# A state-space layer on eight cores: the term from earlier tokens is formed as (C x B) x channel values instead of through a carried state

## The chip, the cores and the metric

The program runs on all 8 cores of one Trainium2 chip. The cores don't exchange anything: core c computes the 128 output tokens from 128·c on, and reads all weights itself. The metric is the device time of the slowest core in microseconds (us); lower is better. A core has five engines that run their own instruction streams and wait for each other by semaphores: TensorE (PE in the rows; PEld is its loading of stationary operands), VectorE (DVE), ScalarE (ACT), GpSimd (POOL) and SyncE (SP, which issues the DMAs here).

## What is computed

One state-space layer (128 heads of 64 channels, 8 groups of 16 heads, state size 128) with residual and layer norm, then a small gated feed-forward layer with integer weights. The part that matters here, cut from the reference:

```python
proj = h @ in_proj_w.T                              # gate, hid, B, C, dt
hBC = silu(causal_conv(hBC, conv_w, conv_b))        # four taps along the tokens
hc = hid * softplus(dt + dt_bias)                   # per head, in chunks of 128 tokens
A_cs = cumsum(A * dt)                               # within a chunk
M = einsum('bcihn,bcjhn->bcijh', C, B) * exp(segsum(A))
Y_diag = einsum('bcijh,bcjhp->bcihp', M, hc)        # from the same chunk
states = einsum('bclhn,bhcl,bclhp->bchpn', B, exp(A_cs[-1] - A_cs), hc)
Y_off = einsum('bclhn,bchpn,bhcl->bclhp', C, prev_states, exp(A_cs))   # from earlier chunks
y = (Y_diag + Y_off + D * hid) * silu(gate)         # then a norm per group, out_proj
```

## The kernel before

Each core receives its own 128 tokens behind all earlier ones, padded with empty tokens in front to 1024 tokens, that is 8 chunks of 128. Only the last chunk (own) is output; the seven earlier ones (`PRE`) matter only through the prefix term `Y_off`.

The main loop runs over 72 tiles of 128 projected channels: for each of 8 groups one B tile and then eight tiles of hidden channels. Tile k goes through the engines in stages, and every engine's loop over k lists its work in a fixed order, with lags (`hid_at(k, 3)` is the hidden tile 3 tiles back). Per tile, TensorE projects 1024 tokens in two halves (`project(k, 0)`, `project(k, 1)`, 12 products each, since each operand is split into a high and a low part and three of the four products are taken: `three_passes`), ScalarE applies the first convolution tap (`first_tap`) and later SiLU, VectorE the three others (`taps`), and TensorE turns the tile from channels x tokens to tokens x channels (`turn`). VectorE's `hidden(m)` multiplies the turned hidden tile by the token weights (decay to the start of the own chunk, dt), ScalarE and GpSimd split it into `hs_hi` and `hs_lo`.

Between the projection halves, TensorE runs small jobs on two PSUM banks, `misc_bank`, which alternate over the list `MISC_JOBS`: a job waits until the job two places ahead of it in the list has been read out of its bank. The jobs are listed by `mid_jobs(k)`, `end_jobs(k)` and, behind the loop, `LAST_JOBS`. A "pair" p is two hidden tiles (256 channels), a "half" h is four (512 channels, 8 heads); H1 = 14 and H2 = 15 are the last halves.

The prefix term goes in four steps before the change. `turn` of a B tile transposes its seven earlier chunks, ScalarE's `b_high` and VectorE's `b_low` split them into `b_hi`, `b_lo`. Job "state" p (`prefix_state`) multiplies them with the split hidden pair, 21 products of 256 columns, and leaves a state of 128 x 256. ScalarE's `state_out(p)` copies it to SBUF. Job "off" h (`from_state`, TensorE) multiplies C of the own tokens with the state of a half, in full fp32 and 512 columns wide; VectorE's `from_state(h)` scales the result by the decay into `y_off`. GpSimd's `gated(h)` then adds `y_off` to y and multiplies by the gate; for the last half VectorE does it.

Other jobs: "c" projects C of a group (`c_feat` after its taps and SiLU), "dec" the decays within the chunk (read out by ScalarE's `decays`, then multiplied with C·B in VectorE's `mixes`), "diag" the term of the own chunk (read out by VectorE's `within_chunk`), "gate", "yt" (transposes y, read out by `high_part` and `low_part`) and "out".

Of the kernel before, what the change touches and what calls it, by code (L numbers as in the profile page):

```python
# [25 lines left out]
P = 128  # L26
# [86 lines left out]
def mid_jobs(k):  # L113

    jobs = [("turn", k - 2 if k > 3 else 0)] * (k >= 3) + [("yt", h) for h in yt_at(k, 1)]
    jobs += [("state", p) for p in pair_at(k, 5) if p % 4 != 1]
    return jobs + [("gate", h) for h in half_at(k, 4)]


def end_jobs(k):  # L120

    jobs = [("turn", 1)] * (k == 3)
    jobs += [("diag", h) for h in half_at(k, 4)] + [("state", p) for p in pair_at(k, 4) if p % 4 == 1]
    jobs += [("c", g) for g in b_at(k, 0)] + [("off", h) for h in half_at(k, 5)]
    for h in dec_at(k):
# [7 lines left out]
LAST_JOBS = [("turn", N_TILES - 2), ("dec", 2 * H2), ("dec", 2 * H2 + 1), ("off", H1), ("state", PAIRS - 2), ("turn", N_TILES - 1),  # L133
             ("gate", H2), ("yt", H1), ("state", PAIRS - 1), ("diag", H2), ("off", H2), ("out", H1), ("yt", H2), ("out", H2)]
# [6 lines left out]
def build(nc, x, valid, norm_w, in_w, params, dt_bias, a_log, d_heads, out_w, w_ffn, s_ffn, s_down, out):  # L141
    cs_parts = nc.dram_tensor("cs_parts", (PARTS, HEADS, P), BF16).ap()

    with ExitStack() as ctx:
# [53 lines left out]
        b_hi = sb("b_hi", [P, 2, PRE, STATE], F32R)  # L198
        b_lo = sb("b_lo", [P, 2, PRE, STATE], F32R)
        state = sb("state", [P, HALF_CH])  # L200
# [28 lines left out]
        s_down_b = state[:, :]  # L229
# [77 lines left out]
        bhi_ready = sem("bhi_ready")  # L307
        blo_ready = sem("blo_ready")
# [4 lines left out]
        state_done = sem("state_done")  # L313
        state_ready = sem("state_ready")
# [12 lines left out]
        off_done = sem("off_done")  # L327
# [48 lines left out]
        def out_parts(t):  # L376
# [6 lines left out]
            return flat(b_hi[:, (GROUPS - 2) % 2, 0:4, :]), flat(b_lo[:, (GROUPS - 2) % 2, 0:4, :])  # L383
# [13 lines left out]
        def _(sp):  # L397
# [84 lines left out]
            sp.dma_start(s_cols[:, :], s_ffn).then_inc(scales_loaded, 16)  # L482
            sp.wait_ge(gate_done, HALVES)
            for i in range(F_IN_H):
                sp.dma_start(f_raw[:, i, :, :], w_ffn[i]).then_inc(f_loaded[i], 16)
            sp.wait_ge(state_done, PAIRS)
            for i in range(F_IN_H, I_TILES):
                sp.dma_start(f_raw[:, i, :, :], w_ffn[i]).then_inc(f_loaded[i], 16)
            sp.wait_ge(off_done, HALVES)
            sp.dma_start(s_down_b, s_down.partition_broadcast(P)).then_inc(s_down_loaded, 16)  # L490
# [6 lines left out]
        def _(pool):  # L497
# [66 lines left out]
            def hidden_lo(m):  # L564
                p = m // 2
                pool.wait_ge(hshi_ready, m + 1)
                if p >= 2:
                    pool.wait_ge(state_done, p - 1)
# [9 lines left out]
            def gated(h):  # L578
                pool.wait_ge(diag_ready, h + 1)
                pool.wait_ge(off_ready, h + 1)  # L580
# [67 lines left out]
        def _(act):  # L648
# [73 lines left out]
            def c_first_tap(g):  # L722
                act.wait_ge(c_done, g + 1)
                if g >= 2:
                    act.wait_ge(off_done, 2 * (g - 1))
# [8 lines left out]
            def b_high(g):  # L734
                act.wait_ge(turn_done, g * GROUP_TILES + 1)
                if g >= 2:
                    act.wait_ge(state_done, 4 * (g - 1))
                nc.scalar.activation(flat(b_hi[:, g % 2, 0:4, :]), turn_bank[0][:, :], ACT.Copy)
# [777 lines left out]
```

## Time and profile before

| | |
|---|---|
| time, median of 3 runs | 793.54 us (792.34 to 796.7) |
| profiled execution, span of the slowest core | 790.4 us (cores: 785.3 to 790.4) |
| TensorE busy | 760.4 us, 96% of the span |
| VectorE, ScalarE, GpSimd busy | 68%, 60%, 58% |
| granted TensorE clock, mean of each core | 0.988 to 0.993 of full speed |
| HBM traffic | 84 GB/s over the span |

For the profiled execution the span is shown, from the first to the last instruction; it is 3.1 us shorter than the median of the timed runs. Busy shares are averages over a start, a long loop and an end that have different limits, so they have to be read by stage.

### The profile page before, as it was taken

Reading aid. Unit: us, or ns where it says so; the run is one execution under the profiler, and the core shown is the slowest. Engines: PE = TensorE matmul, PEld = TensorE weight load, DVE = VectorE, ACT = ScalarE, POOL = GpSimd, SP = SyncE. Lnnn points to the kernel's source line nnn. Section 1 sums busy time; section 2 is a strip of 40 time slices with the busy share of each in tenths; the row PEclk is TensorE's granted clock in tenths of the full one; section 3 lists DMA queues with packets and bytes.
Section 4 is the critical chain, followed back from the end, with each engine's and each line's share of the span. In section 5 each row is a group of like instructions: output and inputs, shape, how many; then the busy total and the mean of one; then the engine's idle time right before and its main releaser. Section 6 shows DMA issues by size and latency. Waiting matters only on the chain.

```text
span 790.3 us, 12123 instructions; the slowest of 8 cores (785.3 to 790.4 us)
## 1 busy us (share of the span) xinstructions
PE 760.4 (96%) x4366; PEld 645.3 (82%) x4382; DVE 537.3 (68%) x769; ACT 476.8 (60%) x726; POOL 456.3 (58%) x331
## 2 busy tenths in 40 slices
PE   5999999999999999999999999999999999996896
PEld 5777888888888888888888888888888888785784
DVE  2798766676766877586847776686757776578533
ACT  4867567574848466565748565666658474746440
POOL 4543857585746666584838666484748565557300
PEclk9999999999999999999999999999999999999899
DMA  6402033223242114023232214213222323015920
GB/s 169 157 18 74 23 84 103 72 81 94 52 124 81 57 38 148 27 80 94 81 94 81 67 34 141 52 55 94 86 89 80 84 58 113 27 35 152 304 97 13
DMA packets 35002, 67.52 MB, mean 85 GB/s; under 512 B 5096, under 2 KB 5480, under 8 KB 34944
## 3 DMA queue, kind: packets, MB, share of 16 engines
q1 hardware_dynamic: 34944, 66.76, 28.6%
q8 instruction: 35, 0.57, 0.3%
q14 instruction: 23, 0.19, 0.1%
HBM read 66.38 MB, written 0.36 MB: 84 GB/s over the span
## 4 chain that ended last, share of the span: by engine, by line
PE 82%; DVE 7%; issue 6%; ACT 2%; DMA 2%; SPq 1%; POOL 0%; POOLq 0%; DVEq 0%; ACTq 0%
PE proj L1218 47%; PE misc L1218 15%; PE turn L1330 7%; PE misc L1360 4%; DVE conv L958 2%; PE misc L1382 2%; PE misc L1384 2%; PE misc L1383 2%; PE misc L1367 2%; DMA w_raw<-in_w 2%; DVE mix L1055 1%; PE misc L1373 1%; PE misc L1307 1%; PE misc L1351 1%; DVE e_t L948 0%
## 5 line engine op out<-in xcount | busy, mean ns | idle before, releaser
L958 DVE SCALAR_TENSOR_TENSOR conv<-proj,par,conv 128x1023 f32<-128x1023 f32 (+2 forms) x216 | 276.6, 1281 | 137.0 <-ACT conv L714 131.8
L1218 PE MATMUL proj<-h_hi,w_hi 128*128 128x512 f32 x584 | 243.0, 416 | 1.8 <-DVE h_lo L934 1.4
L1218 PE MATMUL proj<-h_hi,w_lo 128*128 128x512 f32 x584 | 230.7, 395 | 0.0
L1218 PE MATMUL proj<-h_lo,w_hi 128*128 128x512 f32 x584 | 230.6, 395 | 0.0
L541 POOL TENSOR_TENSOR w_lo<-w_raw,w_hi 128x512 fp32r<-128x512 f32 x72 | 94.6, 1314 | 215.6 <-ACT w_hi L665 215.5
L714 ACT ACTIVATE conv<-proj,par 128x1024 f32<-128x1024 f32 x72 | 86.9, 1206 | 108.0 <-PE proj L1218 108.0
L570 POOL TENSOR_TENSOR hs_lo<-hs_f,hs_hi 128x896 fp32r<-128x896 f32 x63 | 134.9, 2141 | 9.3 <-ACT hs_hi L748 8.6
L1218 PEld LDWEIGHTS proj<-h_hi,w_hi 128*128 128x128 f32 x584 | 109.7, 188 | 28.8 <-issue 4.2
L1218 PEld LDWEIGHTS proj<-h_hi,w_lo 128*128 128x128 f32 x584 | 109.6, 188 | 26.5
L1218 PEld LDWEIGHTS proj<-h_lo,w_hi 128*128 128x128 f32 x584 | 109.9, 188 | 25.0 <-issue 3.4
L720 ACT ACTIVATE conv<-conv 128x1024 f32<-128x1024 f32 x72 | 76.3, 1060 | 68.0 <-DVE conv L958 67.3
L1041 DVE TENSOR_TENSOR hs_f<-turn,weight 128x512 f32<-128x512 f32 (+1 forms) x128 | 73.5, 616 | 29.3 <-PE turn L1330 28.9
L576 POOL TENSOR_TENSOR g_lo<-g_raw,g_hi 128x512 fp32r<-128x512 f32 x62 | 86.3, 1414 | 0.8 <-ACT g_hi L771 0.8
L598 POOL TENSOR_TENSOR wo_lo<-wo_raw,wo_hi 128x512 fp32r<-128x512 f32 x60 | 77.3, 1309 | 3.1 <-ACT wo_hi L806 2.4
L1330 PEld LDWEIGHTS turn<-ident,conv 128*128 128x128 f32 x568 | 66.3, 141 | 12.7 <-issue 1.9
L1330 PE MATMUL turn<-ident,conv 128*128 128x128 f32 x568 | 73.8, 273 | 2.5 <-ACT conv L720 1.4
L748 ACT ACTIVATE hs_hi<-hs_f 128x896 fp32r<-128x896 f32 x64 | 60.6, 947 | 19.3 <-DVE hid_dt L1047 19.3
L1218 PE MATMUL misc<-hs_hi,b_hi 128*128 128x256 f32 x224 | 66.7, 298 | 4.9 <-DVE hs_lo L1162 4.9
L1218 PE MATMUL misc<-hs_lo,b_hi 128*128 128x256 f32 x224 | 63.6, 284 | 0.0
L1218 PE MATMUL misc<-hs_hi,b_lo 128*128 128x256 f32 x224 | 63.6, 284 | 0.0
L1055 DVE SCALAR_TENSOR_TENSOR mix<-decay,cb 128x512 f32<-128x512 f32 x32 | 48.6, 1557 | 0.0
L1218 PEld LDWEIGHTS misc<-hs_hi,b_hi 128*128 128x128 f32 x224 | 43.1, 192 | 5.3 <-ACT gate L777 5.1
(181 smaller groups left out, 1138.3 us busy)
## 6 DMA issues: line engine op xcount, KB each, us to landing
w_raw<-in_w SPq DMA_DIRECT2D x72, 256.0 KB, 4.6
g_raw<-in_w SPq DMA_DIRECT2D x64, 256.0 KB, 4.2
wo_raw<-out_w SPq DMA_DIRECT2D x60, 256.0 KB, 2.8
f_raw<-w_ffn SPq DMA_DIRECT2D x11, 768.0 KB, 12.6
xs<-x SPq DMA_DIRECT2D x4, 512.0 KB, 7.9
w_c<-in_w SPq DMA_DIRECT2D x8, 256.0 KB, 4.5
w_raw<-out_w SPq DMA_DIRECT2D x4, 256.0 KB, 6.2
mix<-in_w SPq DMA_DIRECT2D x1, 256.0 KB, 10.8
```

Source lines behind the costliest of these rows:

```text
L541: nc.gpsimd.tensor_tensor(flat(w_lo[:, n % SPLIT_SLOTS, :, :]), w_raw[:, n % RAW_SLOTS, :], flat(w_hi[:, n % SPLIT_SLOTS, :, :]).bitcast(F ...
L570: nc.gpsimd.tensor_tensor(hs_lo[:, p % 2, :, part], hs_f[:, m % HS_SLOTS, :, :], hs_hi[:, p % 2, :, part].bitcast(F32), ALU.subtract).then ...
L576: nc.gpsimd.tensor_tensor(flat(g_lo[:, q, :, :]), flat(g_raw[:, q, :, :]), flat(g_hi[:, q, :, :]).bitcast(F32), ALU.subtract).then_inc(glo ...
L598: nc.gpsimd.tensor_tensor(lo, out_raw(t)[0], hi.bitcast(F32), ALU.subtract).then_inc(wolo_ready, 1)
L714: nc.scalar.activation(conv[:, k % CONV_SLOTS, :], proj[k % 2][:, :], ACT.Identity, scale=tap_col(g, ct, TAPS - 1), bias=bias_col(g, ct)). ...
L720: nc.scalar.activation(ct, ct, ACT.Silu).then_inc(silu_ready, 1)
L748: nc.scalar.activation(hs_hi[:, p % 2, :, m % 2 * P:m % 2 * P + P], hs_f[:, m % HS_SLOTS, :, :], ACT.Copy)\
L958: nc.vector.scalar_tensor_tensor(dst[:, back:], src[:, 0:TOKENS - back], tap_col(g, ct, TAPS - 1 - back), dst[:, back:], ALU.mult, ALU.add)\
L1041: nc.vector.tensor_tensor(per_head(hs_f[:, slot, c0:c1, :], True), src, wt, ALU.mult)
L1055: nc.vector.scalar_tensor_tensor(mix[:, i % 2, :].rearrange("p (h t) -> p h t", t=P), decay[:, i % 2, :].rearrange("p (h t) -> p h t", t=P ...
L1218: ins = nc.tensor.matmul(out_ap, lhs[a](i), rhs[b](i), start=j == 0, stop=j == len(products) - 1)
L1330: ins = nc.tensor.transpose(turn_bank[c // 4][:, c % 4 * P:c % 4 * P + P], src[:, c * P:c * P + P], ident[:, :])
```

## The change

The product of three matrices is taken in the other order. `turn` of a B tile no longer transposes the seven earlier chunks but multiplies each with `c_feat`, as it did before with the own chunk alone; the result, (C x B) of own tokens by earlier tokens, is split into `cb_hi` and `cb_lo` in place of `b_hi` and `b_lo` (same sizes). Job "prefix" p multiplies these with the split hidden pair, in the same 21 products, and its result is the prefix term itself. VectorE's `from_prefix(p)` scales it into half of `y_off`, once per pair and 256 columns wide. Gone are the job "off", ScalarE's `state_out`, and the tile `state`; `s_down`, which was loaded into that tile at the end, has a tile of its own and is loaded ahead of the feed-forward weights.

```diff
-    jobs += [("state", p) for p in pair_at(k, 5) if p % 4 != 1]
+    jobs += [("prefix", p) for p in pair_at(k, 5) if p % 4 != 1]
...
-    jobs += [("c", g) for g in b_at(k, 0)] + [("off", h) for h in half_at(k, 5)]
+    jobs += [("c", g) for g in b_at(k, 0)]
...
-LAST_JOBS = [("turn", N_TILES - 2), ("dec", 2 * H2), ("dec", 2 * H2 + 1), ("off", H1), ("state", PAIRS - 2), ("turn", N_TILES - 1),
-             ("gate", H2), ("yt", H1), ("state", PAIRS - 1), ("diag", H2), ("off", H2), ("out", H1), ("yt", H2), ("out", H2)]
+LAST_JOBS = [("turn", N_TILES - 2), ("dec", 2 * H2), ("dec", 2 * H2 + 1), ("prefix", PAIRS - 2), ("turn", N_TILES - 1),
+             ("gate", H2), ("yt", H1), ("prefix", PAIRS - 1), ("diag", H2), ("out", H1), ("yt", H2), ("out", H2)]
...
-                    taken = {"c": c_conv, "dec": dec_ready, "state": state_ready, "gate": gate_ready,
-                             "diag": diag_ready, "off": off_ready, "out": half_ready, "yt": ylo_ready}[was]
+                    taken = {"c": c_conv, "dec": dec_ready, "prefix": off_ready, "gate": gate_ready,
+                             "diag": diag_ready, "out": half_ready, "yt": ylo_ready}[was]
...
-                for c in range(PRE if is_b(k) else CHUNKS):
-                    ins = nc.tensor.transpose(turn_bank[c // 4][:, c % 4 * P:c % 4 * P + P], src[:, c * P:c * P + P], ident[:, :])
                 if is_b(k):
                     pe.wait_ge(c_ready, g + 1)
-                    ins = nc.tensor.matmul(turn_bank[1][:, (PRE - 4) * P:], src[:, OWN:], c_feat[:, g % 2, :], start=True, stop=True)
+                for c in range(CHUNKS):
+                    dst, chunk = turn_bank[c // 4][:, c % 4 * P:c % 4 * P + P], src[:, c * P:c * P + P]
+                    if is_b(k):
+                        ins = nc.tensor.matmul(dst, chunk, c_feat[:, g % 2, :], start=True, stop=True)
+                    else:
+                        ins = nc.tensor.transpose(dst, chunk, ident[:, :])
...
+            def from_prefix(p):
+                h, part = p // 2, slice(p % 2 * 256, p % 2 * 256 + 256)
+                dve.wait_ge(prefix_done, p + 1)
+                dve.wait_ge(ecs_ready, 1)
+                if h:
+                    dve.wait_ge(ysum_ready, h)
+                by_head = ecs[:, 4 * p:4 * p + 4].unsqueeze(2).to_broadcast([P, 4, HEAD_DIM])
+                src = misc_bank[MISC_JOBS.index(("prefix", p)) % 2]
+                nc.vector.tensor_tensor(y_off[:, part].rearrange("p (e d) -> p e d", e=4),
+                                        src[:, 0:256].rearrange("p (e d) -> p e d", e=4), by_head, ALU.mult).then_inc(off_ready, 1)
...
-                for h in half_at(k, 6):
-                    from_state(h)
...
+                for p in pair_at(k, 5):
+                    from_prefix(p)
                 for h in yt_at(k, 1):
                     low_part(h)
                 if k:
                     taps(k)
...
             hidden(N_HID - 2)
-            from_state(H1)
+            from_prefix(PAIRS - 3)
...
+            from_prefix(PAIRS - 2)
             low_part(H1)
+            from_prefix(PAIRS - 1)
             within_chunk(H2)
-            from_state(H2)
```

Three places of TensorE's program and one of VectorE's show how the instructions move. First TensorE at the turn of a B tile (the last group's), before and then after; `turn` is the bank pair written, `conv` the tile, and a full fp32 product is one row here but two instructions on the engine.

```order
L1218 MATMUL proj<-h_hi,w_lo 128x512
L1330 MATMUL turn<-ident,conv 128x128 [waits hs_ready,silu_ready]
L1330 MATMUL turn<-ident,conv 128x128 x6
L1333 MATMUL turn<-c_feat,conv 128x128 [waits c_ready]
L1218 MATMUL misc<-hs_hi,b_hi 128x256 [waits hslo_ready,blo_ready,dec_ready]
L1218 MATMUL misc<-hs_lo,b_hi 128x256
```

```order
L1204 MATMUL proj<-h_hi,w_lo 128x512
L1320 MATMUL turn<-c_feat,conv 128x128 [waits c_ready,hs_ready,silu_ready]
L1320 MATMUL turn<-c_feat,conv 128x128 x7
L1204 MATMUL misc<-hs_hi,cb_hi 128x256 [waits hslo_ready,cblo_ready,dec_ready]
L1204 MATMUL misc<-hs_lo,cb_hi 128x256
```

Seven transposes have become products with `c_feat`, and the wait for `c_feat` (`c_ready`) has moved from the eighth to the first. Next TensorE at the end of a group's B tile, where `w_c` is the weight of C and the row with `state` is a job "off".

```order
L1218 MATMUL proj<-h_hi,w_lo 128x512
L1307 MATMUL misc<-h_own,w_c 128x132 [waits c_loaded,diag_ready]
L1307 MATMUL misc<-h_own,w_c 128x132 x3
L1367 MATMUL misc<-state,c_feat 128x512 [waits state_ready]
L1218 MATMUL proj<-h_hi,w_hi 128x512 [waits conv_ready,wlo_ready]
```

```order
L1204 MATMUL proj<-h_hi,w_lo 128x512
L1293 MATMUL misc<-h_own,w_c 128x132 [waits c_loaded,diag_ready]
L1293 MATMUL misc<-h_own,w_c 128x132 x3
L1204 MATMUL proj<-h_hi,w_hi 128x512 [waits conv_ready,wlo_ready]
L1204 MATMUL proj<-h_lo,w_hi 128x512
```

The job is gone, and the next projection follows. Last TensorE behind the loop, from the end of the job "state" (now "prefix") 29 on; the two rows with `cs_flat` are jobs "dec" 30 and 31 of half H2.

```order
L1218 MATMUL misc<-hs_hi,b_lo 128x256
L1330 MATMUL turn<-ident,conv 128x128 [waits hs_ready,silu_ready]
L1330 MATMUL turn<-ident,conv 128x128 x7
L1351 MATMUL misc<-cs_flat,cs_rows 128x512 [waits flat_loaded,rows_loaded,diag_ready]
L1351 MATMUL misc<-cs_flat,cs_rows 128x512 [waits flat_loaded,rows_loaded,state_ready]
L1367 MATMUL misc<-state,c_feat 128x512 [waits state_ready,dec_ready]
L1218 MATMUL misc<-hs_hi,b_hi 128x256 [waits hslo_ready,blo_ready,dec_ready]
```

```order
L1204 MATMUL misc<-hs_hi,cb_lo 128x256
L1322 MATMUL turn<-ident,conv 128x128 [waits hs_ready,silu_ready]
L1322 MATMUL turn<-ident,conv 128x128 x7
L1340 MATMUL misc<-cs_flat,cs_rows 128x512 [waits flat_loaded,rows_loaded,diag_ready]
L1340 MATMUL misc<-cs_flat,cs_rows 128x512 [waits flat_loaded,rows_loaded,off_ready]
L1204 MATMUL misc<-hs_hi,cb_hi 128x256 [waits hslo_ready,cblo_ready,dec_ready]
```

Job "dec" 31 uses the bank of job 29 and waited for `state_ready` (ScalarE's `state_out`); now it waits for `off_ready` (VectorE's `from_prefix`). On VectorE, behind the loop and after the change, that instruction (the first `y_off` row) stands behind `hidden(62)`, and the next one behind the split of the last hidden tile:

```order
L1031 TENSOR_TENSOR hid_dt<-turn,weight 128x128
L1057 TENSOR_TENSOR y_off<-misc,ecs 128x256 [waits ysum_ready,ecs_ready,prefix_done]
L1141 TENSOR_TENSOR g_lo<-g_raw,g_hi 128x512 [waits ghi_ready] x2
L1039 SCALAR_TENSOR_TENSOR mix<-decay,cb 128x512 [waits dec_ready,diag_done,cb_ready]
L1039 SCALAR_TENSOR_TENSOR mix<-decay,cb 128x512 [waits dec_ready]
L1090 SCALAR_TENSOR_TENSOR acc<-out_half,cols,acc 128x512 [waits half_ready,rstd_ready]
L1025 TENSOR_TENSOR hs_f<-turn,weight 128x512 [waits yt_done,diag_done,sq_ready,hslo_ready,turn_done]
L1025 TENSOR_TENSOR hs_f<-turn,weight 128x384
L1029 TENSOR_TENSOR y<-turn,d_row 128x128
L1031 TENSOR_TENSOR hid_dt<-turn,weight 128x128
L1147 TENSOR_TENSOR hs_lo<-hs_f,hs_hi 128x7x128 [waits hshi_ready]
L1057 TENSOR_TENSOR y_off<-misc,ecs 128x256 [waits ysum_ready,ecs_ready,prefix_done]
```

Before, one `y_off` row of 512 columns stood at the first of these two places and none at the second.

## Rows read from the trace of the kernel before

**Rows 1.** The page's head: span of the profiled execution and of the cores.

```profile
span 790.3 us, 12123 instructions; the slowest of 8 cores (785.3 to 790.4 us)
```

**Rows 2.** Windows, the loop's stretch: length, TensorE busy, its clock, DMA share, GB/s.

```profile
58.68:712.70 654.02, 653.89 (x3761) 1.00 0.24 78
```

**Rows 3.** The chain that ended last, group 1: start us, length us, what.

```profile
108.74 0.90 PE misc L1307 x8
109.64 0.86 PE misc L1367 x2
110.50 2.81 PE proj L1218 x12
...
120.22 0.77 PE turn L1330 x7
120.99 0.22 PE turn L1333 x2
```

**Rows 4.** Timeline of the start: start us, us, instruction, idle before it and releaser.

```profile
55.45 0.49 ACT L739 ACTIVATE b_hi<-turn 128x384 fp32r<-128x384 f32 x1
57.19 0.69 DVE L1021 TENSOR_TENSOR b_lo<-turn,b_hi 128x512 fp32r<-128x512 f32 x1
58.68 1.06 PE L1330 MATMUL turn<-ident,conv 128*128 128x128 f32 x8 [0.97 <-DVE cb L1026]
```

**Rows 5.** Timeline of ScalarE in group 1: SiLU of C.

```profile
118.12 0.30 ACT L732 ACTIVATE c_feat<-c_feat 128x128 f32<-128x128 f32 x1
```

**Rows 6.** Timeline of VectorE in groups 3 and 4: taps, and one from_state.

```profile
351.07 3.90 DVE L958 SCALAR_TENSOR_TENSOR conv<-proj,par,conv 128x1023 f32<-128x1023 f32 x3
360.97 3.92 DVE L958 SCALAR_TENSOR_TENSOR conv<-proj,par,conv 128x1023 f32<-128x1023 f32 x3 [3.54 <-ACT conv L714]
...
389.37 3.92 DVE L958 SCALAR_TENSOR_TENSOR conv<-proj,par,conv 128x1023 f32<-128x1023 f32 x3 [2.04 <-ACT conv L714]
...
416.29 0.68 DVE L1072 TENSOR_TENSOR y_off<-misc,ecs 128x512 f32<-128x512 f32 x1
```

**Rows 7.** Timeline behind the loop, from the last decays to the last hidden tile.

```profile
714.40 1.08 ACT L763 ACTIVATE decay<-misc 128x512 f32<-128x512 f32 x2
715.38 2.19 ACT L771 ACTIVATE g_hi<-g_raw 128x512 fp32r<-128x512 f32 x4
715.95 0.28 DVE L1047 TENSOR_TENSOR hid_dt<-turn,weight 128x128 f32<-128x128 f32 x1
717.08 2.53 DVE L1156 TENSOR_TENSOR g_lo<-g_raw,g_hi 128x512 fp32r<-128x512 f32 x2 [0.17 <-ACT g_hi L771]
...
728.01 1.09 DVE L1162 TENSOR_TENSOR hs_lo<-hs_f,hs_hi 128x896 fp32r<-128x896 f32 x1 [1.02 <-ACT hs_hi L748]
```

**Rows 8.** Timeline behind the loop, from the last state product on.

```profile
728.88 1.14 ACT L786 ACTIVATE y_hi<-misc,par 128x128 fp32r<-128x128 f32 x4
729.25 0.55 PE L1218 MATMUL misc<-hs_hi,b_hi 128*128 128x256 f32 x1 [4.90 <-DVE hs_lo L1162]
729.88 0.65 ACT L795 ACTIVATE sq<-y 128x512 f32<-128x512 f32 x1
734.38 1.66 ACT L806 ACTIVATE w_hi<-w_raw 128x512 fp32r<-128x512 f32 x3
735.08 3.77 POOL L598 TENSOR_TENSOR w_lo<-w_raw,w_hi 128x512 fp32r<-128x512 f32 x3 [4.75 <-ACT w_hi L806]
737.72 1.67 DVE L1170 TENSOR_TENSOR y<-y,y_off 128x512 f32<-128x512 f32 x1
738.81 1.72 POOL L598 TENSOR_TENSOR b_lo<-w_raw,b_hi 128x512 fp32r<-128x512 f32 x1
739.43 1.65 DVE L1173 TENSOR_TENSOR y<-y,gate 128x512 f32<-128x512 f32 x1
741.22 0.63 PE L1373 MATMUL misc<-ident,y 128*128 128x128 f32 x4 [1.45 <-DVE y L1173]
```

**Rows 9.** Timeline of the feed-forward layer's end.

```profile
784.78 0.69 DVE L1206 TENSOR_TENSOR gate<-gate,acc 128x512 f32<-128x512 f32 x1
```

More of the change, by code:

```diff
@@ L122, in end_jobs @@
     jobs = [("turn", 1)] * (k == 3)
-    jobs += [("diag", h) for h in half_at(k, 4)] + [("state", p) for p in pair_at(k, 4) if p % 4 == 1]
-    jobs += [("c", g) for g in b_at(k, 0)] + [("off", h) for h in half_at(k, 5)]
+    jobs += [("diag", h) for h in half_at(k, 4)] + [("prefix", p) for p in pair_at(k, 4) if p % 4 == 1]
+    jobs += [("c", g) for g in b_at(k, 0)]
     for h in dec_at(k):
@@ L197, in build @@
         sums.close()
-        b_hi = sb("b_hi", [P, 2, PRE, STATE], F32R)
-        b_lo = sb("b_lo", [P, 2, PRE, STATE], F32R)
-        state = sb("state", [P, HALF_CH])
+        cb_hi = sb("cb_hi", [P, 2, PRE, P], F32R)
+        cb_lo = sb("cb_lo", [P, 2, PRE, P], F32R)
+        s_down_b = sb("s_down_b", [P, D_MODEL])
         cb = sb("cb", [P, 2, P])
@@ L306, in build @@
         turn_done = sem("turn_done")
[L307 to L308 removed]
+        cbhi_ready = sem("cbhi_ready")
+        cblo_ready = sem("cblo_ready")
         cb_ready = sem("cb_ready")
@@ L482, in _ @@
             sp.dma_start(s_cols[:, :], s_ffn).then_inc(scales_loaded, 16)
+            sp.dma_start(s_down_b[:, :], s_down.partition_broadcast(P)).then_inc(s_down_loaded, 16)
             sp.wait_ge(gate_done, HALVES)
@@ L844, in _ @@
                     gate_silu(h)
-                for p in pair_at(k, 5):
-                    state_out(p)
                 for h in yt_at(k, 1):
@@ L875, in _ @@
             split_out_hi(4 * H1 + 1)
-            state_out(PAIRS - 3)
             decays(H2)
@@ L880, in _ @@
             silu(N_TILES - 1)
-            state_out(PAIRS - 2)
             hidden_hi(N_HID - 2)
@@ L888, in _ @@
             square_sum(H1)
-            state_out(PAIRS - 1)
             for t in range(4 * H2, 4 * H2 + 4):
@@ L1362, in within_chunk @@
                 ins.then_inc(diag_done, 1)
-            def from_state(h):
-                dst = misc("off", h)
-                pe.wait_ge(state_ready, 2 * h + 2)
-                nc.tensor.matmul(dst[:, :], c_feat[:, h // 2 % 2, :], state[:, :], start=True, stop=True).then_inc(off_done, 1)
             def turn_y(h):
@@ L1391, in run @@
                     project_c(i)
-                elif kind == "state":
-                    prefix_state(i)
+                elif kind == "prefix":
+                    prefix(i)
                 elif kind == "dec":
@@ L1401, in run @@
                     within_chunk(i)
-                elif kind == "off":
-                    from_state(i)
                 elif kind == "out":
```

79 lines of the change are left out of this document (31 added, 48 removed).

## Prediction

> **What bounds the kernel now.** I read the page's head first, for the span that all sums are made against: 790.4 us on the slowest core, the other cores within 5 us of it [rows 1]. The median of the runs shown, 793.54 us, lies 3.1 us above this span; I carry that difference over unchanged and give the forecast on the runs' scale. Then I read the chain of waits, which shows three stages: a start up to 58.7 us in which the engines wait for each other in turn; a loop from 58.68 to 712.70 us in which the chain stays on TensorE; and an end of 78 us in which it goes from engine to engine. The windows view confirms the middle one: in 654.02 us of the loop TensorE is busy for 653.89 us, at a granted clock of 1.00 [rows 2], its upper level of 2.4 GHz. So in the loop a TensorE instruction removed or added moves the end by its own issue time, as long as the others keep up; and work of VectorE, ScalarE or GpSimd there costs nothing until TensorE waits for it. Behind the loop the opposite holds: there I follow the waits one by one in the timeline.
>
> The price of a TensorE instruction is the time by which it moves its successor. The chain of waits prints just that, whereas the mean busy time of a matmul overlaps with the next one.
>
> **The job "off" goes.** One costs 0.86 us as two instructions [rows 3]. Of the 16, halves 0 to 13 stand in the loop (a half is five tiles behind its last tile, and that of half 14 falls behind the loop): 14 x 0.86 = 12.0 us less on TensorE.
>
> **The turn of a B tile grows.** Before it is seven transposes of 0.77 us together and one product with `c_feat` of 0.22 us (two instructions), 0.99 us [rows 3]. After, it is eight such products. The trace has this very product, chunk as stationary operand and `c_feat` moving: 8 x 0.22 = 1.76 us. Four products in a row with four different stationary operands take 0.90 us at 132 columns, 0.225 us each [rows 3], so loading them stays hidden: 1.80 us. I take 1.78, that is 0.79 us more per group. Seven of the eight stand in the loop: 5.5 us more.
>
> The first one stands in the start, ahead of the chain. There ScalarE's copies of the turned B end at 55.94 us, and VectorE begins the split of them at 57.19 us, because it is held by its own work until then; only at 58.68 us does TensorE go on [rows 4]. A turn that ends 0.8 us later ends the copies at 56.7 us, still 0.4 us early. So this one costs nothing; without that cover it would be 0.8 us.
>
> **The wait for C comes earlier.** `c_feat` was needed by the eighth instruction of the turn and now is by the first, 0.77 us earlier. Its SiLU ends at 118.42 us [rows 5], the turn begins at 120.22 us [rows 3]: 1.8 us to spare, so nothing. TensorE's projections would be queued behind it.
>
> **ScalarE and VectorE.** ScalarE's 32 copies of the state go; ScalarE isn't waited for at those places in the loop, so I count nothing. VectorE gets 32 scalings of 256 columns in place of 16 of 512. One of 512 takes 0.68 us [rows 6] and a product of 128 columns 0.28 us [rows 7]; by these two, 256 columns should take about 0.41 us, an estimate by a straight line. In all 32 x 0.41 - 16 x 0.68 = 2.2 us more on VectorE, hidden in its waits for the first tap: 3.54 and 2.04 us before two of the taps [rows 6]. In one tile of the group it has no such wait: its taps begin at 351.07 us at once. But they end at 354.97 us, and VectorE then waits 3.54 us before the next tile's, so 0.41 us there is given back at once [rows 6]. Without this cover, 32 x 0.41 = 13 us would be exposed.
>
> **The banks.** A prefix product's bank is now set free by VectorE, in order behind `hidden`, in place of ScalarE. The next user of the bank is two jobs on; in the loop at least two halves of a projection, 5.6 us [rows 3], lie between, so nothing waits. Behind the loop it is different, and this is the part of the change that costs.
>
> **Behind the loop, step by step, on the clock of the trace before.** Only a turn and one short product separate job "prefix" 29 from job "dec" 31 of the same bank. VectorE reads the former out only behind `hidden(62)`, which ends at 716.23 us [rows 7]: 716.6 with the scaling. Handing over to TensorE takes 0.15 us (from 729.10 to 729.25) [rows 7, 8]; the product itself I put at no more than the 0.43 us of one 512-column instruction of "off" [rows 3]. ScalarE's second decay then begins at 717.2 us in place of 714.9 [rows 7], 2.3 us later. Queued behind it on ScalarE are the four copies `g_hi`; VectorE's `g_lo` waits for them already (0.17 us) [rows 7], and behind that come `mixes`, `hidden(63)` and the split of the last hidden tile. Its end moves from 729.1 to 731.4 us.
>
> Then job "yt" 14, whose bank is that of "prefix" 30, waits for a second scaling, which stands behind this split: 0.41 + 0.15 us and 0.63 us for the four transposes [rows 8] put the start of the last prefix product at 732.6 in place of 729.25 us [rows 8]. Behind the own-chunk term the job "off" 15 is gone: 0.9 us back. The add of `y_off` starts at 737.72 + 3.3 - 0.9 = 740.1 us.
>
> Now the two VectorE instructions that add `y_off` and multiply by the gate. They took 1.67 and 1.65 us while GpSimd was splitting output weights until 740.53 us [rows 8]; one of the same shape beside an idle GpSimd takes 0.69 us [rows 9]. The first ends 0.5 us after GpSimd's third split, the second 0.6 us after its fourth. After the change GpSimd's splits come no later than now, since ScalarE's copies ahead of them no longer stand behind a `state_out` that waits for the last product: transposes until 732.6, `y_hi` 1.14, a square of 0.65 and a first copy of 0.55 us [rows 8] give 735.0, and four splits of 1.28 us end at about 740.2 us. So the two instructions run nearly alone and take 1.4 us: y is ready at 741.5 us, where it was at 741.1.
>
> The Trainium skill, "SBUF — State Buffer", section "SBUF: two separate sides", states that VectorE instructions with two SBUF inputs and GpSimd take a shared port pair for a whole instruction, while the other is blocked. By this rule the relief is real, and the trace agrees: both slow instructions end 0.5 to 0.6 us after a split. With the relief the loss so far is 0.4 us, without it 2.3.
>
> Last, job "yt" 15 stands behind "out" 14. Its 12 products begin at 739.3 us, when the own-chunk term is done, and take 2.8 us like the 12 of a projection half [rows 3]: 742.1 us, where "yt" 15 began at 741.22. That is the later of the two, so the end loses 0.9 us.
>
> The earlier load of `s_down` has nothing behind it on SyncE that could start sooner, and nobody waits for it.
>
> **Sum.** -12.0 + 5.5 + 0.9 = -5.6 us: a span of 784.8 us and a time of 787.9 us.
>
> **Rivals.** One half per cent, 4.0 us, is about what a measurement of this kernel can tell from no change.
>
> First: the end costs its full price. If TensorE, after the longer wait ahead of the last prefix product, is still at its lower level (1.2 GHz) during "out" 14, its 12 products take 5.6 us in place of 2.8 and "yt" 15 begins at 744.9: 3.7 us lost, 790.7 us. For it: the first product after the wait of 4.9 us ran for 0.55 us [rows 8]. Against: some 6 us of prefix and own-chunk products lie between.
>
> Second: the end costs nothing or gains. TensorE has less idle between "out" 14 and "out" 15 than now, so the clock may stay up there; I put this at 1.5 us gained: 785.5 us.
>
> Third, on the other side: `from_prefix` becomes what VectorE waits for. It stands ahead of `taps` in the same in-order queue and waits for a product that ends 2.5 us after the turn that `hidden` (1.5 us) needs; where the first tap is ready by then, each wait of 1.0 us and 0.41 us of work delays the taps, and TensorE two tiles on. In the tile without slack (351.07) [rows 6] that would be 1.4 us in each of 8 groups, 11 us: 793.5 - 5.6 + 11 = 799 us. It decides once the 3.54 us behind that tile are used up. VectorE is late there anyway, so the product should be done when it arrives.
>
> Fourth: the change doesn't shorten the loop, since the freed time turns into waits for ScalarE or VectorE at the tiles where "off" stood: 793.5 + 0.9 = 794.4 us. Against it: every wait of VectorE for first taps is a wait for TensorE in the end.
>
> **How the numbers follow.** My forecast as above has 0.55 (its own range 786.5 to 789.3), the first rival 0.20, the second 0.13, the third 0.07, the fourth 0.05. Leaving out the last two and the far part of the first, the range is 785.2 to 791.0 us. Faster by over 0.5% (below 789.6 us): nearly all of the forecast, the second rival, and a third of the first: 0.73. Slower by over 0.5% is the third rival: 0.07. Between: 0.20.
>
> **What the new profile would show.** In the chain, B turns as 16 instructions of about 1.78 us, no "off", and TensorE busy throughout the loop, which is 6.5 us shorter. Behind it, "dec" 31 waiting for `y_off`, about 3 us after "dec" 30; "yt" 14 waiting for the next `y_off`; the two y instructions at about 0.7 us each; the last prefix product some 3 us later relative to the loop's end. New idle of TensorE inside the loop would prove me wrong, and so would B turns of well over 1.8 us.

## The result and the profile after

The changed kernel takes 786.59 us (785.8 to 787.08 in 4 runs) where the kernel before takes 795.12 us on the same chip (792.34 to 798.37 in 4): a ratio of 0.9877, with a 95% interval of 0.9847 to 0.9908. Two later comparisons gave 0.9893 (0.9857 to 0.9928) and 0.9902 (0.987 to 0.9935). It is faster, by 8 to 10 us. Executions in which cores of a die ran slowed (mean granted clocks from 0.97 down to 0.81, times of 813 to 894 us) are left out throughout.

First the page's head of the changed kernel, and the windows row of its loop, with the columns of [rows 2]:

```profile
span 784.3 us, 12142 instructions; the slowest of 8 cores (781.2 to 784.3 us)
...
59.61:708.03 648.42, 648.31 (x3781) 1.00 0.25 78
```

The span is 6.1 us under that of [rows 1], the loop 5.6 us shorter than in [rows 2] (5.4 us from turn to turn, as in the table below) and still filled by TensorE. Then the chain of waits in group 1, to be set beside [rows 3]:

```profile
109.67 0.90 PE misc L1293 x8
110.57 2.79 PE proj L1204 x12
...
120.28 1.78 PE turn L1320 x16
122.07 2.48 PE misc L1204 x21
...
131.46 2.83 PE misc L1204 x24
```

"off" is gone between the first two rows, and the turn of B is 16 instructions of 1.78 us. The last row is a "gate" job, which the change doesn't touch; it comes back below. Behind the loop, the list of TensorE's waits and the timeline of the same core:

```profile
PE misc L1357 <- DVE y_off L1057: 5.6, 1, 5.6
PE misc L1340 <- DVE y_off L1057: 2.9, 1, 2.9
```

```profile
712.14 0.39 PE L1340 MATMUL misc<-cs_flat,cs_rows 128*128 128x512 bf16 x1 [2.86 <-DVE y_off L1057]
...
726.66 0.41 DVE L1057 TENSOR_TENSOR y_off<-misc,ecs 128x256 f32<-128x256 f32 x1
727.13 1.12 PE L1357 MATMUL misc<-ident,y 128*128 128x128 f32 x4 [5.56 <-DVE y_off L1057]
...
730.63 3.77 POOL L594 TENSOR_TENSOR w_lo<-w_raw,w_hi 128x512 fp32r<-128x512 f32 x3 [2.67 <-ACT w_hi L795]
...
734.27 0.69 DVE L1156 TENSOR_TENSOR y<-y,y_off 128x512 f32<-128x512 f32 x1
734.36 1.74 POOL L594 TENSOR_TENSOR cb_lo<-w_raw,cb_hi 128x512 fp32r<-128x512 f32 x1
...
734.99 1.67 DVE L1159 TENSOR_TENSOR y<-y,gate 128x512 f32<-128x512 f32 x1
...
736.80 0.63 PE L1357 MATMUL misc<-ident,y 128*128 128x128 f32 x4 [0.47 <-DVE y L1159]
```

Both new waits are there: "dec" 31 for `y_off` (2.86 us), and "yt" 14 for the next `y_off`, behind the split of the last hidden tile (5.56 us). The add of `y_off` now takes 0.69 us, but the multiplication by the gate still 1.67 us, beside GpSimd's fourth split, which ends at 736.10.

One core of one execution doesn't settle the end, so I took the stages from the timeline of every core, by the first instruction of each job. Medians over 12 cores before and 24 after (from two and three profiles, without the cores of the lower clock told of next), in us:

| stage | before | after |
|---|---|---|
| start, up to the second turn | 58.5 | 58.3 |
| loop, second turn to last but one | 653.85 | 648.43 |
| from there to "yt" 15 | 27.0 (26.9 to 28.7) | 28.8 (28.6 to 29.4) |
| the 12 products of "out" 15 | 4.30 | 2.83 |
| sum behind the loop, up to the end of "out" 15 | 33.7 | 34.0 |
| then up to the feed-forward layer | 5.0 | 5.0 |
| feed-forward layer, to the end | 37.3 | 37.3 |

The change by itself is thus worth -5.4 in the loop and +0.3 behind it. The 12 products of "out" 15 have two lengths: 2.8 us on 5 of the 12 cores before and on 22 of the 24 after, 4.2 to 4.4 us on the others, so their median says little more than which is the commoner. The start differs by less than its scatter from core to core (56.4 to 61.6 us). The timed 8 to 10 us hold something else. Another execution of the kernel before was profiled (run e8_before below), with core 1 and core 4 in the windows view:

```profile
core 1: us, PE busy (x), PEclk, DMA share, GB/s
72.00:702.00 630.00, 629.88 (x3611) 1.00 0.26 75
750.00:760.00 10.00, 10.00 (x72) 0.81 0.39 157
760.00:778.00 18.00, 18.00 (x104) 0.81 0.00 1
...
core 4: us, PE busy (x), PEclk, DMA share, GB/s
...
750.00:760.00 10.00, 10.00 (x77) 1.00 0.13 51
760.00:778.00 18.00, 18.00 (x125) 1.00 0.00 0
```

On cores 0, 1, 6 and 7 TensorE is granted 0.81 of its clock from 740 us to the end, and the feed-forward layer takes 43.2 us; on the four others it takes 37.3 us at 1.00. Such cores show in the timed runs by a mean clock below 0.984: of the executions with the cores listed, 36 of 63 of the kernel before have some (median 797.6 us, the others 792.3), and 2 of 16 of the changed kernel (789.9; the others 787.0). Without them the change gives -5.3 us on the slowest core, and -4.7 us in the median of all cores at the full clock (787.9 to 783.2). The rest of the timed gain is this level of the clock, met less often.

### The profile page after: what moved, and what is told of

Same layout as the page of the kernel before. It is cut to its first block, busy times and chain, and to the rows that moved or that the text cites. A ratio compares the mean times of both kernels' runs of the same rounds, so it can differ in the third digit from the quotient of the medians.

```text
span 784.3 us, 12142 instructions; the slowest of 8 cores (781.2 to 784.3 us)
## 1 busy us (share of the span) xinstructions
PE 755.7 (96%) x4406; PEld 648.5 (83%) x4406; DVE 532.4 (68%) x785; ACT 467.3 (60%) x694; POOL 455.0 (58%) x331
## 4 chain that ended last, share of the span: by engine, by line
PE 86%; DVE 5%; issue 5%; DMA 1%; ACT 1%; SPq 1%; POOL 0%; POOLq 0%; DVEq 0%; ACTq 0%
PE proj L1204 50%; PE misc L1204 15%; PE turn L1322 7%; PE misc L1349 4%; PE misc L1366 2%; DVE conv L942 2%; PE misc L1368 2%; PE misc L1367 2%; PE turn L1320 2%; DMA mix<-in_w 1%; PE misc L1357 1%; PE misc L1340 1%; PE misc L1293 1%; DVE mix L1039 0%; DVE acc L1090 0%
## 5 line engine op out<-in xcount | busy, mean ns | idle before, releaser
L1204 PE MATMUL proj<-h_hi,w_hi 128*128 128x512 f32 x584 | 238.2, 408 | 0.4 <-DVE conv L942 0.4
L1025 DVE TENSOR_TENSOR hs_f<-turn,weight 128x512 f32<-128x512 f32 (+1 forms) x128 | 73.4, 615 | 29.4 <-PE turn L1322 29.1
L1322 PEld LDWEIGHTS turn<-ident,conv 128*128 128x128 f32 x512 | 59.7, 141 | 11.3 <-ACT conv L716 1.8
L1322 PE MATMUL turn<-ident,conv 128*128 128x128 f32 x512 | 66.4, 273 | 1.8 <-ACT conv L716 1.5
L1204 PE MATMUL misc<-hs_hi,cb_hi 128*128 128x256 f32 x224 | 66.5, 297 | 0.0
L1204 PE MATMUL misc<-hs_lo,cb_hi 128*128 128x256 f32 x224 | 63.7, 284 | 0.0
L1204 PE MATMUL misc<-hs_hi,cb_lo 128*128 128x256 f32 x224 | 63.6, 284 | 0.0
L661 ACT ACTIVATE w_hi<-w_raw 128x512 fp32r<-128x512 f32 x72 | 45.1, 626 | 0.2 <-DMA w_raw<-in_w 0.2
L1039 DVE SCALAR_TENSOR_TENSOR mix<-decay,cb 128x512 f32<-128x512 f32 x32 | 44.3, 1423 | 0.0
```

The lines of the kernel that those rows point to most:

```text
L661: nc.scalar.activation(flat(w_hi[:, n % SPLIT_SLOTS, :, :]), w_raw[:, n % RAW_SLOTS, :], ACT.Copy)\
L1025: nc.vector.tensor_tensor(per_head(hs_f[:, slot, c0:c1, :], True), src, wt, ALU.mult)
L1204: ins = nc.tensor.matmul(out_ap, lhs[a](i), rhs[b](i), start=j == 0, stop=j == len(products) - 1)
L1322: ins = nc.tensor.transpose(dst, chunk, ident[:, :])
```

## Experiments: the loop

**e1_turn** takes the products out of the turn of B and leaves the rest of the change; the prefix term is then formed without C.

```diff
-                    if is_b(k):
+                    if is_b(k) and c == PRE:
                         ins = nc.tensor.matmul(dst, chunk, c_feat[:, g % 2, :], start=True, stop=True)
```

> The changed kernel, but the turn of a B tile transposes its seven earlier chunks as before (the prefix term is then B x channel values, without C). If the product in place of the transpose costs TensorE 0.80 us per turn, the loop is 7 x 0.80 = 5.6 us shorter than in the changed kernel, about 642.8 us, and the time 5 to 6 us lower. Rival: the two rates cost the loop less, because something else would hold TensorE there; then the loop shortens by less than 4 us.

**e2_off** puts TensorE's work of "off" back as one product of the same size per half, whose result the next product overwrites.

```diff
                 n = 2 * (h % 2) + i % 2
+                if i % 2 == 0 and h < H1:
+                    nc.tensor.matmul(dst[:, :], ones[:, :], h_own[:, :, 0:P], start=True, stop=True)
                 nc.tensor.matmul(dst[:, :], cs_rows[:, g * P:g * P + P], cs_flat[:, n * 512:n * 512 + 512],
```

> The changed kernel with a product of the size of the old job off (full fp32, 512 columns) put ahead of the first decay product of each of 14 halves in the loop. If TensorE alone sets the loop, the loop grows by 14 x 0.87 = 12.1 us to 660.5 us and the time by 12 us. Rival: the loop has room for it behind other engines; then it grows by less than 8 us.

Measured, with the loop as the median over the cores: e1_turn 641.90 us, 11.95 below before, which is 14 x 0.853; its time is 0.9842 of before (0.9801 to 0.9883). e2_off 659.18 us, 10.75 above the changed kernel, and 1.0041 of before (1.0015 to 1.0067), slower. The loop follows TensorE's instructions one for one. In e2_off the added product takes 0.83 us per tile, and 0.11 us per group come back at the turn of B, so 7 x (2 x 0.83 - 0.11) = 10.9.

But e1_turn to the changed kernel is 6.53 us, and seven turns by 0.80 us are 5.6. The spacing of the turns shows where the rest is: the tile behind each turn of B takes 13.85 us in place of 13.71, and 0.10 us of this is a "gate" job of 24 products that grew. The chain of the kernel before and of e1_turn:

```profile
92.47 2.83 PE misc L1218 x24
...
130.60 2.73 PE misc L1218 x24
```

```profile
120.12 0.76 PE turn L1322 x7
120.88 0.22 PE turn L1320 x2
...
130.49 2.73 PE misc L1204 x24
```

Of two such jobs in a group one ran in 2.83 and one in 2.73 us; the changed kernel has 2.83 for both. **e4_turn2** asks whether the products in the turn do this or the 0.8 us; its prefix term is formed without C too.

```diff
-                        ins = nc.tensor.matmul(dst, chunk, c_feat[:, g % 2, :], start=True, stop=True)
+                        ins = nc.tensor.matmul(dst, chunk, c_feat[:, g % 2, :], start=True, stop=True) if c == PRE else \
+                            [nc.tensor.transpose(dst, chunk, ident[:, :]) for again in range(2)][-1]
```

> What is changed in the computation: seven of the eight fp32 products of the turn of B give way to two plain transposes each, into the same place, so the prefix term is B times channel values without C, as in the version with plain transposes; the turn only has its length back. Question: why 24 untouched gate products behind the turn of B run 121.4 ns apart in the changed kernel and 117.1 before (the stretch of that tile 13.85 us against 13.71), while with seven single transposes (641.9 us for the loop) they run as before. Seven more transposes by 0.109 us lengthen the turn by 0.77 us per group, close to the 0.80 us that the products add. Theory 'shift': the later products are slower because 0.8 us more in the turn moves them against the work of the other engines; then the stretch of that tile takes 13.85 us again and the loop 641.9 + 7 x (0.77 + 0.16) = 648.4 us. Rival 'fp32 products': the slower rate comes with the products in the turn themselves; then that stretch takes 13.71 us and the loop 641.9 + 7 x 0.77 = 647.3 us.

```profile
120.99 1.53 PE turn L1321 x14
122.52 0.22 PE turn L1320 x2
...
132.13 2.83 PE misc L1204 x24
```

The loop took 648.23 us and the job 2.83: the theory "shift" holds against 647.3 us of its rival. A longer turn moves the job against the other engines' work, and the quicker of its two rates (24 products 113 ns apart, against 118) is lost. Why it has two rates stays open: before, GpSimd's `g_lo` ran into the beginning of this job and a weight split inside it, afterwards one weight split at its beginning, but the spacing is even through the whole job.

## Experiments: behind the loop

**e3_act** moves ScalarE's second last decay, which waits for "dec" 31, behind the copies `g_hi`; **e5_early** moves the scaling that "yt" 14 waits for.

```diff
-            decays(H2)
+            decays(H2, (0,))
             for t in range(4 * H2, 4 * H2 + 4):
                 gate_hi(t)
+            decays(H2, (1,))
```

> The changed kernel, with ScalarE's four copies g_hi of the last half put between the two last decays instead of behind both. If the wait of decay product 31 for VectorE costs the end through g_hi (2.15 us from turn 70 to turn 71), VectorE then goes on without waiting, and the last y is ready 2 to 2.7 us sooner. Rival: VectorE and GpSimd take turns at the same work later and give back less than 0.7 us.

```diff
             mixes(H2)
+            from_prefix(PAIRS - 2)
             add_group(GROUPS - 2)
...
-            from_prefix(PAIRS - 2)
             low_part(H1)
```

> The changed kernel with one VectorE product moved: the scaling of the last but one prefix term (256 columns, 0.41 us) stands right behind the last mixes, ahead of the sum of output group 62, in place of behind the last low half of the hidden values. In the profile of the changed kernel TensorE's turn of y group 14 waits 5.56 us for just this scaling (it frees the bank), and the last prefix term can start only behind that turn, at 727.9 us. Theory: the turn moves into the wait, the last prefix term starts when its low half is there (about 726.7 to 727.2 us in those times, 0.7 to 1.1 us sooner), and the stretch from the last but one turn of a tile to the turn of y group 15 (28.6 to 29.3 us on the eight cores) shrinks by 0.5 to 1.1 us. Rival: the multiplication by the gate still ends with GpSimd's fourth split of the output weights, which nothing here moves; then the stretch shrinks by less than 0.3 us.

**e6_all** has both, and `from_prefix(PAIRS - 3)` ahead of `hidden(N_HID - 2)`; **e7_all_warm** adds `keep_clock(8)`, 8 products on TensorE whose result nobody reads, behind the last "gate" job.

> Three moves of order in the end of the changed kernel together: the second of ScalarE's last two decays behind the high halves of the last gate weights (alone it gave 1.1 to 1.4 us), VectorE's scaling of the last but one prefix term right behind the last mixes, and its scaling of the one before that ahead of the hidden values of the last but one tile. Theory: what they give adds up, so that the stretch from the last but one turn of a tile to the turn of y group 15 falls from 28.6 to 29.3 us to 26.2 to 27.0 us, and the profiled span by 1.9 to 2.5 us against the changed kernel. Rival: the chain runs through GpSimd's splits and the hidden values of the last tile, whichever engine is relieved; then no more than the 1.1 to 1.4 us of the first move appear.

> The three moves of order of the run before, and besides 8 products of 128 x 128 ones on TensorE behind the last gate products, in the place where TensorE waits 5.6 us in the changed kernel and where afterwards the first 12 of the 21 products of the last prefix term run 0.21 us apart in place of 0.117 us, which is the lower clock. Theory: with work in the wait the granted clock stays at its upper level, the 21 products take 2.5 us in place of 3.7 us, and the stretch up to the turn of y group 15 falls by a further 0.8 to 1.4 us. Rival: the wait left after the 1.8 us of filling is still long enough for the clock to fall, or the multiplication by the gate waits for GpSimd's split anyway; then the stretch is as without the filling, within 0.3 us, or longer if the filling stands in the way of the turn of y group 14.

| | last but one turn to "yt" 15, us | time, us | ratio to before |
|---|---|---|---|
| changed kernel | 28.6 to 29.4 | 786.59 | 0.9877 |
| e3_act | 27.2 to 27.5 | 786.09 | 0.9879 (0.9837 to 0.9921) |
| e5_early | 27.4 to 28.8 | 786.39 | 0.988 (0.9832 to 0.9928) |
| e6_all | 25.8 to 27.0 | 784.64 | 0.9879 (0.9834 to 0.9924) |
| e7_all_warm | 25.5 to 26.7 | 788.34 | 0.9877 (0.9819 to 0.9936) |

Against the median of 28.8 us e3_act gains 1.5 us, less than the 2.15 us by which the turn came later: `g_lo` starts at once, but takes 3.47 us in place of 2.5 and `mixes` 4.32 in place of 3.5, now beside GpSimd's `g_lo`, its two products on y and its split `hs_lo`. e5_early gains 1.3 us on five cores of eight and at most 0.2 on the others. In e6_all the median gain is 2.2 us, and e7_all_warm adds 0.8, the lower end of what its theory gave. Where the splits come in time, the two instructions that GpSimd held up are free of it; VectorE's timeline of e6_all on core 5:

```profile
729.80 0.71 DVE L1157 TENSOR_TENSOR y<-y,y_off 128x512 f32<-128x512 f32 x1
730.55 0.69 DVE L1160 TENSOR_TENSOR y<-y,gate 128x512 f32<-128x512 f32 x1
```

In executions with all cores at the full clock e6_all takes 784.3 us (four executions) where the changed kernel takes 787.0: in that comparison the quickest version here that computes the whole layer. Its ratio over all runs doesn't show it, because two of its six executions have cores at 0.81 to the end (789.3 and 789.1 us), as have two of e7_all_warm's four.

**e9_warm** fills the changed kernel's wait of 5.56 us.

```diff
             for kind, i in LAST_JOBS:
                 run(kind, i)
+                if (kind, i) == ("gate", H2):
+                    keep_clock(20)
```

> The changed kernel with 20 products of 128 x 128 ones on TensorE behind the last gate products, some 4.4 us at the upper clock, in the wait of 5.56 us that stands there. Theory: the clock is kept through the wait, the last prefix term's 21 products, now 3.7 us with the first twelve 0.21 us apart, take 2.5 us, and the stretch from the last but one turn of a tile to the turn of y group 15 falls from 28.5 to 29.3 us to 27.3 to 28.1 us. Rival: the multiplication by the gate in front of that turn still ends with GpSimd's fourth split of output weights at 736.1 us, so that less than 0.4 us appear. On the clock at the very end: if the level of 0.81 there comes only when TensorE comes back from its half level shortly before, no core shows it in these executions; if it comes without that, one or two executions in five do.

It took 789.48 us, 0.9911 of before (0.9878 to 0.9945), slower than the changed kernel. TensorE on core 1, windows:

```profile
722.00:732.00 10.00, 10.00 (x79) 1.00 0.99 339
732.00:738.00 6.00, 3.03 (x12) 0.79 0.99 331
738.00:746.00 8.00, 8.00 (x45) 0.73 0.99 313
```

The clock stayed up through the last prefix term, but "yt" 15 came at most 0.5 us sooner on six cores and 1 us later on two: the rival is right, the gate's multiplication waits for GpSimd's split. And the clock then fell in the next wait, ahead of "out" 15, whose 12 products took 4.4 to 5.3 us on six cores in place of 2.8. In this kernel, work put into one wait moved the fall into the next. In its five executions no pair of cores has the low mean clock that 0.81 to the end leaves (the lowest of a core is 0.984).

## Experiments: the time of the slowest core

**e0_again** and **e11_after** are the changed kernel unchanged, **e8_before** the kernel before; **e10_before_warm** is the kernel before with `keep_clock(18)` behind ("yt", H1) in `LAST_JOBS`.

> The changed kernel once more, to narrow its ratio. By the traces the loop is 5.4 us shorter, the end 0 to 3.2 us (by the state of TensorE's clock in the last products), the start equal but for chance: a ratio of 0.989 to 0.993. Rival: the first timing (0.9877) holds a gain outside these stages; then the ratio stays at 0.988 or below.

> The kernel before, unchanged, for one more profile of all its cores. In about two of three timed executions of it some cores show a mean granted clock of 0.976 to 0.981 in place of 0.99, and spans of 793 to 796 us in place of 785 to 790; the one profile of it read so far has no such core, the changed kernel's executions almost none. In the profiles of two variants of the changed kernel such cores run the stretch behind the last output product at a granted clock of 0.81 in 43.2 us, in place of 37.3 us at 1.00. Theory: the same stretch carries the kernel before's excess, so that cores with a lower clock here have 43.2 us there and the loop's 653.9 us as before; the timed gain of the change, 8 to 9 us, then is about 4.7 us of work and the rest this stretch. Rival: the lower clock lies in the loop, which then takes 659 to 660 us on such cores with the end at 37.3 us. If no core is at the lower clock in this execution, it tells nothing on this.

> The kernel before with 18 products of 128 x 128 ones on TensorE behind the turn of y group 14, some 4 us at the upper clock, in the place where it waits 4.9 us for the last low half of the hidden values. The last profile of the kernel before has two pairs of cores at a granted clock of 0.81 from 740 us to the end (stretch behind the last output product 43.2 us, others 37.3 us); it set in 6.8 to 7.3 us after the clock had come back from its half level at about 733 us, the fall behind that wait. 25 of 35 timed executions of the kernel before have such cores by their mean clock. Theory: the level of 0.81 needs that fall and return; with the wait filled, none or one of the executions shows cores at a mean clock of 0.976 to 0.982, and the slowest core takes 790 to 793 us in place of 796 to 799 us. Rival: it comes whenever all cores run dense products behind a wait, whatever the clock did; then about 7 in 10 executions still show it.

> The changed kernel, unchanged, once more beside the kernel before, to count the executions in which some cores end at the granted clock of 0.81 (mean clock 0.976 to 0.982 of such a core). So far 28 of 51 timed executions of the kernel before had such cores (12 of 16, 5 of 9, 8 of 10 and 3 of 16 in four lots), and of the changed kernel one of eight had a single core at 0.983. Theory: the changed kernel meets this level less often, so that none or one of its executions has such cores while a good part of those of the kernel before beside it have. Rival: the level comes and goes with the lot and has nothing to do with the change; then both kernels have it about equally often. Where no core is at the lower level, the two should differ by 4 to 6 us: loop 5.4 us shorter, the end about as long.

e0_again took 787.97 us (0.9893), with the same stages as in the first profile. e8_before hit an execution with cores at 0.81: loop 653.8 to 653.9 us on all cores, the feed-forward layer 43.2 on four and 37.3 on four. The theory of the end is right. e10_before_warm has a ratio of 1.0 (0.9978 to 1.0022), and its theory of the level finds no support. Only one core in its nine executions has a mean clock below 0.984, but this mark doesn't hold here: with the wait ahead of the last "state" product filled, most cores of this kernel have means of 0.990 to 0.999, where most of the kernel before have 0.988 to 0.995. In four of the nine executions whole pairs of cores have 0.983 to 0.986 and spans of 791.2 to 793.2 us, where those at 0.994 and more have 783.3 to 789.3. That is the distance, about 0.012 and 6 us, at which the cores at 0.81 stand in e8_before. By this the level came in four of nine executions, in spite of the filled wait, beside 3 of 16 of the kernel before; no profile shows such an execution, so this stays an inference.

The one profile of e10_before_warm, with all cores at the full clock to the end, shows what the filling is worth by itself: "yt" 15 comes 25.4 us behind the last but one turn in place of 27.0, and the end of "out" 15 at 30.6 in place of 33.7 (medians of its cores). A filling like it cost the changed kernel 2 us in e9_warm (36.0 in place of 34.0); here it pays.

In e11_after, 787.36 us, 1 of 8 executions has such cores, and 8 of 12 of the kernel before. Where both kernels ran beside each other and the cores are listed, 2 of 12 executions of the changed kernel have such cores (in one of the two a single core, at 0.983) and 20 of 28 of the kernel before. So the changed kernel meets the level less often; what in it does that is not shown. Its variants meet it too (e1_turn in 2 of 5 executions, e2_off in 1 of 11, e3_act in 1 of 5), and one chip gave the kernel before 8 of 10 and later 3 of 16.

## Why the prediction was right, and where it wasn't

**"off" at 0.86 us.** Right: removed alone it gives 11.95 of the 12.0 us.

**The turn of B at 1.78 us, the first one free, the wait for C free.** Right: 1.78 in the chain; the start is as long as before, within its scatter; the turn follows the projection without a wait.

**The loop's sum.** -12.0 + 5.5 was to be -6.5 and is -5.4. The term "seven of the eight stand in the loop: 5.5 us more" was mis-sized: per group the turn takes 0.81 us more and the tile behind it 0.14, of which the other tiles give back some 0.02, so the turn costs 7 x 0.93 = 6.5 us. I had taken the rate of other products as given.

**VectorE and the banks in the loop.** Right: 256 columns take 0.41 us, and TensorE is busy for 648.31 of 648.42 us. The third and fourth rivals didn't occur.

**Behind the loop.** Counted from the last but one turn (712.5 before, 708.03 after), "dec" 31 was to make the next turn 2.3 us later, and it is 2.15; the last prefix product was to begin 20.1 us on (732.6), and begins at 19.9 (727.90). From there the working failed twice. The add of `y_off` was to start at 27.6 and starts at 26.2, since I had left the last prefix product and the own-chunk term behind it their old lengths: 4.6 and 1.95 us before, 3.7 and 1.70 now. TensorE's clock fell in the wait ahead of that product both times, but came back sooner: all of its 21 instructions run 0.21 us apart before, only the first twelve now and the rest 0.12. The windows and the start of the own-chunk term, first of the kernel before (core 4, the profile of the prediction; its product begins at 729.25 [rows 8]) and then of the changed one:

```profile
727.00:732.00 5.00, 2.75 (x13) 0.55 1.03 420
732.00:737.00 5.00, 5.00 (x29) 0.77 0.85 262
```

```profile
733.86 2.11 PE L1360 MATMUL misc<-hid_dt,mix 128*128 128x64 f32 x16
```

```profile
727.00:732.00 5.00, 4.87 (x29) 0.65 1.00 295
732.00:737.00 5.00, 4.53 (x28) 1.00 0.98 313
```

```profile
727.90 0.56 PE L1204 MATMUL misc<-hs_hi,cb_hi 128*128 128x256 f32 x1
...
731.62 1.89 PE L1349 MATMUL misc<-hid_dt,mix 128*128 128x64 f32 x16
```

And being early, the multiplication ran into GpSimd's fourth split again. "The two instructions run nearly alone and take 1.4 us" missed: the first takes 0.69 us, the second 1.67. The Trainium skill, "SBUF — State Buffer", section "SBUF: two separate sides", says that the engine that comes first holds the shared port pair for its whole instruction; the trace agrees. The add begins at 734.27, just ahead of the fourth split (734.36): it takes its 0.69 us, and the split 1.74 where the three before it took 1.26 to 1.30. The multiplication begins at 734.99, inside the split, and ends 0.56 us after it. The rule held, only the meeting was timed wrongly.

**"yt" 15 behind "out" 14.** Wrong: "out" 14 begins at 733.32 at the full clock and is not the later of the two. "yt" 15 comes at 28.77 us, where core 4 of before had 28.72. But core 4 was one of two late cores of that profile; the six others had 26.9 to 27.4. Against the median the end loses 1.8 us, more than my 0.9.

**The second rival.** Its mechanism, to which I gave 0.13, fits what happened to "out" 15: 2.83 us in place of 4.30, a gain of 1.5 us, with TensorE's wait ahead of "yt" 15 down from 1.45 [rows 8] to 0.47 us. That the shorter wait is the reason is not shown: five cores of before have the short "out" 15 as well. This gain and the loss above leave +0.3 us.

**From span to time.** I carried over 3.1 us. In every execution with the cores listed the time lies 1.7 to 2.1 us above the span of its own slowest core; so the other 1.1 us says that the profiled execution was quicker than the median of its three. Whether cores at 0.81 made that difference is not known, as the cores of those runs are not listed. The changed kernel's first timed runs lie 2.3 us above its span.

**The total.** Forecast was a span of 784.8 us, and it is 784.3; but the two slowest cores compared differ in other terms than I had. The loop gives 5.4 us in place of 6.5. The end of core 3 is 1.6 us shorter than that of core 4 before, nearly all of it "out" 15 (2.85 against 4.41), where I had 0.9 us longer. The start is 0.9 us longer by scatter. Between span and time there are 0.8 us less. So the forecast of 787.9 us is near 786.6 in part by luck: +1.1 for the loop and +0.9 for the start stand against -2.5 for the end and -0.8 for the step from span to time.

## What to carry to other kernels

Where one engine fills a loop, price a change by issue times from the chain: here this was right to 1% for the job that went, and 1.0 of 6.5 us short for the turn that grew. Allow for a second rate of the same product when the work is shifted in time. Behind the loop, read every core before taking one as the base, and ask of each shortened wait what its instruction now meets. A mark such as a mean clock is good for the kernel that it was read from, not for a variant with other waits. And where the slowest core sets the time, look at the spread of granted clocks over the executions of the kernel before: a profile of a good execution can leave out part of what the time is made of.

## What the hardware did that was not expected

The granted clock has a level of 0.81 besides the full and the half one (2.4 and 1.2 GHz). In the profiled executions it was never granted in the loop, where all eight cores run products without a break for 650 us at 1.00. It set in only behind the loop (in e8_before at 740.3 to 740.6 us), on neighbouring cores together (0 and 1, 6 and 7 there, 2 and 3, 4 and 5 in e7_all_warm, within 0.2 us in their own spans), and stayed to the end, apart from a fall to the half level: 5.9 us more in the last 37.3. The Trainium skill, "TensorE: Matmul & The Clock Gate", section "Part 1: The HAM clock gate (the "warmup" mystery)", knows 13/16 of the clock as a limit of current that a whole die meets when three of its cores run dense products. The ratio agrees. The level on single pairs of a die, with the other pair at 1.00, doesn't, and here the measurement decides. The loop's 1.00 doesn't either, but 28 of the chip's 64 token chunks are empty in the loop, and no run here shows what full ones would do.
